# Four transfers for each image's input, and the second image's input loaded and normalised later

### Which function is being tuned?

```python
# x: (16, 128, 56, 56) float32; each core has 2 images, 128 channels on 128 partitions, 3136 pixels
x = x + L0(_gn(x))        # _gn: mean and variance over 32 groups of 4 channels and all pixels
x = x + L1(_gn(x))

def L0(x):                # x is the normalised input
    k = relu(bn(conv3x3(x, ke_w, groups=8)))
    w = relu(bn(conv1x1(interleave(x, k), em1_w, groups=2)))
    w = gn(conv1x1(w, em2_w, groups=2) + em2_bias)      # 9 tap weights for each 8 channels
    v = bn(conv1x1(x, c1_w, groups=2))
    y = relu(bn(sum over 9 taps of w[tap] * shifted(v, tap)))
    a = softmax(se(mean(y + k)))
    return y * a0 + k * a1

def L1(x):
    offset = conv3x3(x, offset_w) + offset_b
    return relu(gn(deform_conv3x3(x, offset, deform_w)))
```

### What was edited?

The input of each image comes in four transfers (chunks 0 and 1, 2 and 3, 4 and 5, 6) instead of two (chunks 0 to 3, 4 to 6), each with a semaphore of its own on which the statistics wait. The second image's input is no longer issued ahead of image 0's staging copies but between the second and the third group of them. The statistics of image 1 move to the end of turn 3 of the order of work, and its mean, scale and normalising to the end of turn 4; before, they stood ahead of the first ten dummy matmuls and in turn 1.

```diff
+X_PARTS = ((0, 2), (2, 4), (4, 6), (6, CHUNKS))
@@ def work_order():
-    out = [("x_stats", 0), ("x_mean", 0), ("x_scale", 0), ("x_norm", 0), ("x_stats", 1), ("x_mean", 1), ("x_scale", 1),
-           ("keep_clock", 10)]
+    out = [("x_stats", 0), ("x_mean", 0), ("x_scale", 0), ("x_norm", 0), ("keep_clock", 10)]
     for c in range(CHUNKS + 2):
         turn = part_b_pieces(0, c)
         if c == 0:
             turn += [*em1(0, 0), ("keep_clock", 8)]
         elif c == 1:
-            turn = [stage for stage in turn if stage[0] not in ("em1", "h")] + [("x_norm", 1)]
+            turn = [stage for stage in turn if stage[0] not in ("em1", "h")]
+        elif c == 3:
+            turn += [("x_stats", 1)]
+        elif c == 4:
+            turn += [("x_mean", 1), ("x_scale", 1), ("x_norm", 1)]
         out += turn
@@ semaphores
-        x_in = [[sem(f"x_in_{n}_{i}") for i in range(2)] for n in range(IMAGES)]
+        x_in = [[sem(f"x_in_{n}_{i}") for i in range(len(X_PARTS))] for n in range(IMAGES)]
@@ SyncE
             def load_x(n):
-                for i, (lo, hi) in enumerate(((0, HALF * CPX), (HALF * CPX, PIX))):
-                    sp.dma_start(x_of[n][:, lo:hi], x_d[n][:, lo:hi]).then_inc(x_in[n][i].sem, 16)
+                for i, (lo, hi) in enumerate(X_PARTS):
+                    sp.dma_start(x_of[n][:, lo * CPX:hi * CPX], x_d[n][:, lo * CPX:hi * CPX]).then_inc(x_in[n][i].sem, 16)
 
             def stage_image(n):
                 for g, (cs, b) in enumerate(zip(KE_GROUPS[n], KE_BUFFER[n])):
+                    if (n, g) == (0, 2):
+                        load_x(1)
@@
             load_x(0)
             for tile, name in LOADS[:EARLY_LOADS]:
                 sp.dma_start(tile, dram[name]).then_inc(consts_in.sem, 16)
-            load_x(1)
             stage_image(0)
             stage_image(1)
@@ VectorE
             def x_stats(n):
                 for c in range(CHUNKS):
-                    if c in (0, HALF):
-                        dve.wait_ge(x_in[n][c // HALF].sem, 16)
+                    for i, (lo, hi) in enumerate(X_PARTS):
+                        if c == lo:
+                            dve.wait_ge(x_in[n][i].sem, 16)
                     last = nc.vector.bn_stats(st[:, c, :], chunk(x_of[n], c))
```

More of the change, by code:

```diff
@@ L698, in of @@
             return slice(first, first + 1)
-        HALF = 4
         OUT_PARTS = ((FINISH,), (2, 4, 6, FINISH))
```

### Where does the old version spend its time?

One profiled execution on the slowest core, in us unless ns is written; L12 is line 12 of the kernel. 1 busy time (PEld: TensorE's weight loads), 2 busy tenths in 40 slices (PEclk: granted clock), 3 DMA queues, 4 the chain that ended last, 5 costly groups with the idle time before them and its releaser, 6 DMA issues.

```text
span 574.1 us, 7803 instructions; the slowest of 8 cores (571.2 to 574.1 us)
## 1 busy us (share of the span) xinstructions
PE 486.4 (85%) x2454; PEld 305.6 (53%) x2454; DVE 363.2 (63%) x815; ACT 346.9 (60%) x805; POOL 190.4 (33%) x404
## 2 busy tenths in 40 slices
PE   0499949999925798789999897999999999999990
PEld 0343314555514244457777674554676767877760
DVE  3402475798989688876766985454666666667504
ACT  1255501524431014998898985775998899999733
POOL 1000003666645068543652543031122343321000
PEclk9999968999966899899999998999999999999996
DMA  8766610514000000000000000000000002000003
GB/s 193 196 143 155 153 26 1 132 43 114 27 5 0 4 8 10 7 2 2 0 1 1 2 1 3 1 14 2 10 1 0 2 2 112 2 1 1 1 0 116
DMA packets 10405, 21.44 MB, mean 37 GB/s; under 512 B 3189, under 2 KB 5257, under 8 KB 10232
## 3 DMA queue, kind: packets, MB, share of 16 engines
q1 hardware_dynamic: 10360, 20.89, 14.1%
HBM read 5.27 MB, written 3.21 MB: 15 GB/s over the span
## 4 chain that ended last, share of the span: by engine, by line
PE 57%; ACT 15%; DVE 14%; issue 8%; SPq 3%; DMA 2%; POOL 1%; ACTq 0%; POOLq 0%; DVEq 0%
PE pair L1591 10%; PE pair L1602 8%; PE pair L1522 6%; PE pair L1575 6%; PE pair L1630 6%; ACT pair L993 5%; PE pair L1558 5%; PE pair L1559 4%; ACT S L997 3%; ACT sampled L971 3%; PE pair L1613 3%; PE pair L1494 2%; DVE S L1340 2%; DVE S L1330 2%; DMA x<-in_x 2%
## 5 line engine op out<-in xcount | busy, mean ns | idle before, releaser
L993 ACT ACTIVATE pair<-pair 121x560 f32<-121x560 f32 (+1 forms) x180 | 124.0, 689 | 35.2 <-PE pair L1630 34.9
L1330 DVE SCALAR_TENSOR_TENSOR S<-pair,S 121x280 f32<-121x280 f32 (+1 forms) x180 | 86.7, 482 | 74.2 <-ACT S L997 73.0
L1591 PE MATMUL pair<-S,gT 121*128 121x225 f32 (+3 forms) x416 | 132.0, 401 | 0.8 <-DVE S L1340 0.5
L1602 PE MATMUL pair<-sampled,def_w 128*128 128x280 f32 (+2 forms) x378 | 123.5, 415 | 0.7 <-ACT sampled L971 0.7
L1221 DVE SCALAR_TENSOR_TENSOR xp<-pair,gw,vp 128x448 f32<-128x448 f32 x119 | 78.3, 679 | 23.6 <-PE pair L1559 22.7
L971 ACT ACTIVATE sampled<-pair 128x225 f32<-128x225 f32 (+2 forms) x208 | 83.8, 404 | 15.4 <-PE pair L1591 14.3
L997 ACT ACTIVATE S<-pair 121x280 f32<-121x280 f32 (+1 forms) x180 | 78.7, 437 | 0.1
L1602 PEld LDWEIGHTS pair<-sampled,def_w 128*128 128x128 f32 x378 | 69.6, 190 | 13.8 <-issue 1.5
L1591 PEld LDWEIGHTS pair<-S,gT 121*128 121x128 f32 x416 | 67.6, 191 | 13.4 <-ACT sampled L971 3.4
L827 POOL TENSOR_TENSOR y_im<-y_im,xp 128x448 f32<-128x448 f32 x42 | 44.9, 1069 | 52.0 <-DVE xp L1227 47.4
L827 POOL TENSOR_TENSOR xp<-xp 128x448 f32<-128x448 f32 x42 | 45.4, 1081 | 39.6 <-DVE xp L1227 35.6
(11 more groups left out here) (155 smaller groups left out, 659.9 us busy)
## 6 DMA issues: line engine op xcount, KB each, us to landing
stage<-xp SPq DMA_DIRECT2D x48, 130.2 KB, 2.4
stage<-xp SPq DMA_DIRECT2D x72, 72.2 KB, 2.1
x<-in_x SPq DMA_DIRECT2D x2, 896.0 KB, 7.5
out<-d_im SPq DMA_DIRECT2D x1, 1568.0 KB, 5.2
x<-in_x SPq DMA_DIRECT2D x2, 672.0 KB, 9.2
out<-vp SPq DMA_DIRECT2D x3, 448.0 KB, 3.6
def_w<-in_def_w SPq DMA_DIRECT2D x1, 576.0 KB
sel<-in_sel SPq DMA_DIRECT2D x1, 429.6 KB
```

The costliest lines, as they stand in the source:

```text
L993: nc.scalar.activation(both, both, ACT.Abs).then_inc(ax_ready.sem, 1)
L1330: nc.vector.scalar_tensor_tensor(to, bank[2 * (q % 2) + 1][0:SRC, 0:columns(q // TAPS)], -1.0, to, ALU.add, ALU.mult).then_inc(p_ready.sem, 1)
L1591: mm(bank[BANKS["sample", i, k][0][0]][:, 0:nt * SIZE[b] * SIZE[j]], gT[:, j, :], s_of(i)[:, t0:t0 + nt, :, START[j]:START[j] + SIZE[j]], ...
L1602: last = mm(bank[BANKS["conv", i, p][0][0]][:, 0:n], def_w[:, t, :], samples_of(i)[:, t, at:at + n], start=t == 0, stop=t == TAPS - 1)
```

### What were the times without the change?

| | before |
|---|---|
| time, median of 3 runs | 577.56 us (577.06 to 577.71) |
| time of the profiled execution | 575.89 us |
| span of the profiled execution, slowest core | 574.1 us (the 8 cores: 571.2 to 574.1) |
| TensorE matmul busy (PE) | 486.4 us, 85% |
| VectorE busy (DVE) | 363.2 us, 63% |
| ScalarE busy (ACT) | 346.9 us, 60% |
| GpSimd busy (POOL) | 190.4 us, 33% |
| share of the chain that ended last | PE 57%, ACT 15%, DVE 14%, issue 8%, SPq 3%, DMA 2% |

### Faster or slower?

Run time went up by 1.1%.

| | before | after |
|---|---|---|
| time, median | 577.51 us (577.06 to 577.71) | 584.23 us (581.72 to 585.23) |
| ratio to before | | 1.0111, 95% interval 1.0076 to 1.0146 |
| time of the profiled execution | 575.89 us | 581.72 us |
| its span, slowest core | 574.1 us (8 cores: 571.2 to 574.1) | 579.9 us (8 cores: 575.0 to 579.9) |
| PE / DVE / ACT busy | 486.4 / 363.2 / 346.9 us | 489.8 / 363.0 / 346.6 us |

The change made the kernel slower by 1.1%, or 6.7 us between the medians. The range of the prediction ended at 580.7 us.

A forecast was written before the change was run, and what follows sets the result against it. The prediction took image 1's input (transfer, statistics, mean, then dummy matmuls) to set ke's start, leaving image 0's path after the change. Terms -2.9 + 1.9 + 1.6 + 0.2 gave about +0.8 us: 578.3 us, between 575.3 and 580.7.

The forecast's parts named there:

- they come just in time: Third staging group, beside image 1's later transfers: they compete, but the group was expected just in time; no loss priced.
- ke may start 2.9 us sooner: Kernel start: image 1's input leaves the path and image 0's statistics end some 1.2 us earlier; ke gains 2.9 us.
- About 1.9 us lost: First ke matmuls: dummy matmuls run about ten microseconds ahead, so TensorE runs slower behind an idle stretch; about 1.9 us lost.
- The mean ... about 1.1 us late and takes 0.5 us: End of turn 4: image 1's mean, awaited by TensorE, ready about 1.1 us late, taking 0.5 us; 1.6 in the sum.
- Perhaps 0.2 us: Turn 5: ScalarE's long normalising of image 1 pushes the last evictions, by perhaps 0.2 us.

### Why was the prediction wrong?

**The main cause.** The slowdown of 6.7 us (584.23 us against 577.51) comes mostly from the place of image 1's four transfers in SyncE's queue of issues. With those transfers put back ahead of the staging copies, and all else of the change kept, the kernel took 579.61 us: the ratio to before fell from 1.0111 to 1.0041, so about 4 us hang on that. SyncE issues the 48 copies of the first four groups (12 copies for one or two chunks) one after another, 0.6 us each, and on the slowest core of the changed kernel it did so without a pause from 16.2 to 50 us. The four transfers added 2.1 us of issue in front of the third group of copies (chunk 3), and two copies behind them took 1.8 us longer to issue than usual. TensorE therefore waited there for the third and the fourth group (1.57 and 1.99 us), and behind the second wait the granted clock was 0.55 to 0.68 for 4 us, mostly the 1.2 GHz level. With the same transfers issued by ScalarE at nearly the same time, the ratio was 1.0061: the traffic stayed, SyncE's queue was free of it, and most of the loss was gone. Not all: on three cores TensorE then waited 1.4 to 2.1 us for copies that landed late beside the transfers.

The Trainium skill, "DMA: Bandwidth & Descriptors", section "Issuing engines are not separate DMA queues", says that issuing from several engines saves only the sequencer's issue time, which it calls usually small beside the transfer. The trace agrees that the engines are shared (copies still took up to 6.9 us to land beside the transfers). But the issue time mattered here, 0.59 us for a copy that takes 2.3 us to land: moving the four transfers off SyncE was worth 0.5% of the time.

**The step that failed most: "they come just in time".** The prediction said that image 1's later transfers compete with the third staging group, which it expected to come just in time, and gave this no price. It was worth about 4 us of the 6.7. By the medians of the eight cores, the fourth chunk (the third group) started 9.9 us behind the second instead of 9.0, and 9.0 again with the transfers put back in front; the fifth chunk then started 1.3 us sooner. On the slowest core the low clock behind the wait came on top. The prediction had the rows to see it: copies of about 0.6 us each in a row, and four more issues in front of them.

**"ke may start 2.9 us sooner."** Three errors. The start was read from the slowest core of the trace, whose ke began at 27.2 us; the middle core's began at 26.0, and the change brought it to 24.5, 1.4 us sooner. The four arrivals were to end the statistics of image 0 by 1.2 us sooner; on the slowest core the last transfer came only at 10.5 us and they ended 0.3 us sooner, and on the middle core the staging began 0.7 us sooner. And the sooner start was worth nothing: in the changed kernel the low clock used it up, and without that the next chunk waits for the second group of copies. With 40 dummy matmuls instead of 10, ke of the first chunk ran at full speed from 24.4 us, TensorE then waited 1.1 to 2.6 us, and the second chunk still started at 33.22 us, where it had started before (33.23). A gain at the head of a stretch counts only if the next thing in the stretch was waiting for it.

**"About 1.9 us lost" to the clock.** The mechanism was right: behind an idle stretch of 7 to 8 us the first 24 ke matmuls took 4.2 to 4.7 us on all eight cores, at a granted clock of 0.50 on five of them and 0.66 on a sixth. Against the 2.46 us of seven cores before that is up to 2.2 us, and from the first chunk to the second it took 9.6 us instead of 7.3 (middle of the eight), so that the second chunk started 1.0 us late in spite of the sooner start. But filling the idle stretch with 40 dummy matmuls did not help (ratio 1.0130). The wait moved between the first and the second group, and on three cores the clock fell there. With the fill, the transfers put back and the normalising moved, six cores had spans of 573.0 to 574.0 us and two had 577.3 and 579.8; the time is that of the slowest.

The Trainium skill, "TensorE: Matmul & The Clock Gate", section "HAM oscillation — how this bites in real kernels", describes this form of loss: a wait for transfers between bursts of matmuls lets the clock fall, and each burst starts cold. The traces agree for waits of about 2 us on some cores (24 matmuls in 3.94 and 4.16 us instead of 2.46); on others waits of 2.11 to 2.48 us were not followed by it.

**"The mean ... about 1.1 us late and takes 0.5 us."** The mechanism was right, and the size nearly: 1.6 us forecast, 1.2 us measured. With the transfers put back, the step from the fifth to the sixth chunk took 6.8 us on the middle core against 5.65 before; on its slowest core TensorE waited 0.8 us for the mean. In the changed kernel itself the wait was hidden where the chunk ahead of it was already late.

**"Perhaps 0.2 us" for ScalarE's normalising.** Mis-sized by more than 1 us. From the seventh chunk to the averaging of the kernel weights every core took 14.2 to 14.9 us, against 13.1 before; with the normalising moved to the last turn, behind all evictions, it was 13.1 again, and the ratio 1.0089. The prediction saw 3.3 us of ScalarE work, but not that ScalarE first stands idle for 3.5 us on every core, as its order of work makes it wait for image 1's scale and shift from VectorE, nor that the evictions of two turns queue up behind both.

**What the four transfers did.** Alone, in the kernel before, 576.96 against 576.99 us. All of the loss thus lies in the reordering. With image 1's transfers put back in front, the 0.4% that is left comes from its late statistics, mean and normalising, and from the idle stretch at the start that they leave. They were not run one by one; in the trace of that kernel the middle of the eight cores was 0.5 us late at the fifth chunk, lost 1.2 us more at the mean and 0.8 us more behind the seventh chunk. About 1 us of the middle core's span loss in the changed kernel came behind the first tap and was not traced.

### What carries over to other kernels?

A queue that issues transfers one after another is an engine like any other: when its issues fill a stretch without a gap, whatever is put in front of them delays every group behind. Here that cost more than the shared transfer engines did. Before pricing an earlier start, look for what the next step waits for: if that is another queue, the start buys only idle time, and on TensorE idle time can cost the clock. Read such a start from the middle core as well as from the slowest, and price in-order work by the evictions that queue behind it.

### What was not expected of the hardware?

Waits of 1.95 and 2.04 us between two groups of matmuls were followed by the lower clock on two cores (24 matmuls in 3.94 and 3.60 us), and waits of 2.11 to 2.48 us on three other cores of the same run were not (2.46 us). The length of the wait alone does not tell which; what does was not found.

Single copies take longer to issue than the usual 0.59 us in every kernel, at different places: before, one of the third group took 1.0 to 1.5 us on each core; with image 1's transfers queued ahead of that group, up to 2.2 us; with 40 dummy matmuls one of the second group took 0.9 to 2.2 us, although no large transfer stood right ahead of it. With the transfers in ScalarE's queue no copy of the first three groups took over 0.96 us. What holds an issue up is open.
